# The main loop of a Mamba and mixture-of-experts kernel written out as a straight program on five engines

## The diff under test

The hardware loop over the 8 sequences becomes a Python loop on all five engines, so each engine's program holds the 128 turns one after the other, with constants where the loop's register stood. Three tests that told a loop turn from the prologue by the type of the turn number now test its value; VectorE's counter for its own order is no longer kept by round. The order of the operations on each engine stays as it was.

```diff
 # sync (DMA issue)
-                if not isinstance(p, int):
+                if p >= 2:
                     sp.wait_ge(S["dbx_done"], 2 * p)
-            with sp.Fori(0, BATCH) as b:
+            for b in range(BATCH):
                 for half in range(2):
                     for pr in range(PAIRS):
                         c = b * 2 + half
 # gpsimd
-            with pool.Fori(0, BATCH) as b:
+            for b in range(BATCH):
 # scalar
-                    if not isinstance(g, int):
+                    if g > 0:
                         act.wait_ge(S["B_stored"], 16 * g)
-            with act.Fori(0, BATCH) as b:
+            for b in range(BATCH):
 # tensor
-            with pe.Fori(0, BATCH) as b:
+            for b in range(BATCH):
 # vector
-                if not isinstance(g, int):
+                if g > 0:
                     dve.wait_ge(S["dbx_done"], (g - 1) * STATE + 2)
-            PER_CHUNK = KD * TAPS - 1 + 1
-            with dve.Fori(0, BATCH) as b:
-                with chain.turn(b, BATCH, 2 * PER_CHUNK + PAIRS):
-                    for half in range(2):
-                        for pr in range(PAIRS):
+            for b in range(BATCH):
+                for half in range(2):
+                    for pr in range(PAIRS):
...
```

More of the change, by code:

```diff
@@ new lines, in _ @@
+            for b in range(BATCH):
+                for half in range(2):
+                    for pr in range(PAIRS):
+                        c = b * 2 + half
+                        u = c * PAIRS + pr
+                        g, ahead = c + 1, 1 - half
+                        scan0_of(u, pr * 2, half)
+                        if pr == 1:
+                            gate(c, ahead)
+                        scan1_of(u, pr * 2 + 1, half)
+                        if half == 0:
+                            keep_last(u, pr * 2)
+                        hidden_stats(u)
+                        times_C(u, pr * 2 + 1, 1, half)
+                        hidden_norm(u)
+                        times_C(u, pr * 2, 0, half)
+                        if pr == CONV_TURN - 1:
+                            convolve(g, 0)
+                        if pr == CONV_TURN:
+                            convolve(g, 1)
+                            pad_left(half == 0)
+                        if pr == BC_TAKEN:
+                            bc_residue(g, ahead)
+                        if pr == BC_TAKEN + 2:
+                            bc_lowest(g, ahead)
+                        if pr == DT_TAKEN + 1:
+                            finish_dt(g, ahead)
```

## The program it belongs to

```python
def mamba(x):                                   # state 16, 4 taps
    x_ssm, x_gate = split(x @ W_in + b_in)
    x_conv = silu(causal_depthwise_conv(x_ssm))
    Bm, Cm = split(x_conv @ W_bc + b_bc)
    dt = softplus(x_conv @ W_dt + b_dt)
    # for each time step: h = h * exp(dt * A) + (dt * xt) * Bt ;  y = sum_n h * Ct + xt * D
    y = scan(...) * silu(x_gate)
    return layernorm(y @ W_out + b_out + x)

def experts(x):                                 # 8 experts, the 2 best of each token
    h = gelu(layernorm(x @ w1 + b1))
    return layernorm(sum_top2(h @ w2 + b2) + x)

xn = layernorm(x)
return x + mamba(xn) + experts(xn)
```

## The kernel as it stood

| what | before |
|---|---|
| time, median of 3 runs | 1953.91 us (1951.15 to 1957.84) |
| the profiled execution's own time | 1955.46 us |
| its span | 1953.7 us |
| instructions in the span | 30,672 |
| TensorE busy (matmul) | 1618.4 us, 83% |
| VectorE busy | 1556.1 us, 80% |
| ScalarE busy | 1462.6 us, 75% |
| GpSimd busy | 970.7 us, 50% |
| mean granted TensorE clock | 0.915 |

### Profiler output for the unedited kernel

The page is one execution under the profiler, slowest core; times in us unless marked ns, Lnnn a source line. Parts: engine busy times, 40 slices in busy tenths (PEclk is TensorE's granted clock), DMA queues, the critical chain, the costliest instruction groups (busy, mean ns, idle before and its releaser), DMA issues.

```text
span 1953.7 us, 30672 instructions
## 1 busy us (share of the span) xinstructions
PE 1618.4 (83%) x6978; PEld 989.5 (51%) x6979; DVE 1556.1 (80%) x2529; ACT 1462.6 (75%) x2553; POOL 970.7 (50%) x563
## 2 busy tenths in 40 slices
PE   5665738988998898989889988999798899976799
PEld 4343414655555555555555555565555556543344
DVE  4544439998999889888989998899899899931797
ACT  3333327987979698888879896989798788956576
POOL 2645465655656456556546564655565555522000
PEclk9766668999999999999999999899999999989799
DMA  7974563333333333333333333333333333322884
GB/s 240 288 280 175 185 239 100 92 93 90 88 90 85 96 81 100 94 89 90 91 88 85 95 90 90 80 101 90 78 103 88 92 80 97 85 52 37 274 273 152
DMA packets 182902, 235.23 MB, mean 120 GB/s; under 512 B 45865, under 2 KB 148524, under 8 KB 182719
## 3 DMA queue, kind: packets, MB, share of 16 engines
q1 hardware_dynamic: 141234, 171.83, 29.1%
q0 software_dynamic: 26160, 36.06, 10.0%
q10 hardware_dynamic: 15328, 25.20, 3.7%
HBM read 149.33 MB, written 83.70 MB: 119 GB/s over the span
## 4 chain that ended last, share of the span: by engine, by line
DVE 26%; PE 24%; ACT 23%; issue 17%; ACTq 3%; another core or an unknown queue 2%; DMA 1%; SPq 1%; DVEq 1%; POOL 1%; POOLq 0%
DVE area L1276 6%; DVE area L1289 5%; ACT area L660 4%; DVE area L1306 4%; PE psX L975 3%; PE psH L965 3%; ACT L699 3%; ACT psD L654 3%; DVE area L1285 3%; ACT L702 2%; ACT h_T L694 2%; DVE more L1338 2%; PE psY L996 2%; PE psY L1140 2%
## 5 line engine op out<-in xcount | busy, mean ns | idle before, releaser
L539 POOL TENSOR_TENSOR area<-area,more 128x1024 f32<-128x1024 f32 x258 | 604.3, 2360 | 607.5 <-DVE area L1285 321.7
L1306 DVE TENSOR_TENSOR area<-area,psD 128x1024 f32<-128x1024 f32 x256 | 311.4, 1216 | 0.0
L965 PE MATMUL psH<-w_sb,ffn_xT 128*128 x544 | 279.4, 637 | 7.3 <-ACT ffn_xT L670 5.6
L975 PE MATMUL psX<-w_sb,h_T 128*128 x1088 | 275.0, 398 | 0.8 <-ACT y_out L676 0.8
L516 POOL DMA_INDIRECT expert_d<-y_out,meta x139 | 222.8, 1603 | 83.8 <-ACT y_out L676 57.5
L996 PE MATMUL psY<-ident,area 128*128 128x128 f32 x2048 | 251.0, 276 | 0.0
L975 PEld LDWEIGHTS psX<-w_sb,h_T 128*128 128x128 f32 x1088 | 211.7, 198 | 62.5 <-issue 33.4
L660 ACT ACTIVATE area<-area,A_sb 128x512 f32<-128x512 f32 x258 | 171.6, 712 | 90.0 <-DVE area L1285 49.3
L996 PEld LDWEIGHTS psY<-ident,area 128*128 128x128 f32 x2048 | 222.4, 141 | 13.7 <-issue 0.6
L694 ACT ACTIVATE h_T<-psT,be_T,g_T 128x128 f32<-128x128 f32 x540 | 202.5, 459 | 26.4 <-PE psT L955 26.2
L654 ACT ACTIVATE psD<-area,A_sb 128x512 f32<-128x512 f32 x258 | 178.0, 690 | 39.0 <-POOL area L528 12.2
(11 more groups left out here) (188 smaller groups left out, 2578.5 us busy)
## 6 DMA issues: line engine op xcount, KB each, us to landing
more<-B_rows_d SPq DMA_DIRECT2D x130, 512.0 KB, 4.0
xin<-sorted_x SPq DMA_DIRECT2D x137, 128.0 KB, 2.0
more<-ssm_d SPq DMA_DIRECT2D x18, 512.0 KB
area<-xnT_d SPq DMA_DIRECT2D x17, 512.0 KB
mamba_d<-mo_stage SPq DMA_DIRECT2D x17, 512.0 KB, 2.8
area<-L_attn_x SPq DMA_DIRECT2D x8, 1024.0 KB
xnT_d<-w_sb ACTq DMA_DIRECT2D x16, 512.0 KB, 3.9
expert_d<-area ACTq DMA_DIRECT2D x8, 1024.0 KB
```

Source lines behind the costliest of these rows:

```text
L539: pool.tensor_tensor(inflow[:, k], dtx, B_rep[par][:, k].rearrange("p (a t) -> p a t", a=1).to_broadcast([P, KD, CHUNK]), ALU.mult).then_i ...
L965: nc.tensor.matmul(psH[:, :], ffn_xT[:, k, :], w1_sb[:, bass.ds(e, 1), k, :].rearrange("p o h -> p (o h)"), start=(k == 0), stop=False)
L975: nc.tensor.matmul(psX[:, DIM:2 * DIM], h_T[:, buf, k, :], w2_sb[:, bass.ds(e, 1), k, :].rearrange("p o d -> p (o d)"), start=(k == 0), st ...
L1306: V.tensor_tensor(h, h, C_rep[k].rearrange("p (a t) -> p a t", a=1) .to_broadcast([P, KD, CHUNK]), ALU.mult).then_inc(S[f"hC{k}_done"], 1)
```

## On the chip

The kernel now needs 2.7% less time.

The straight program takes 1906.10 us (median of 10 runs, 1902.26 to 1919.07) against 1958.21 us of the kernel before in the runs beside it (10 runs, 1950.06 to 1978.45; the three runs shown ahead had a median of 1953.91). The ratio is 0.9731, 95% interval 0.9697 to 0.9765, so 52 us were saved.

What follows compares the result with a forecast made beforehand. No single engine was taken to bound the main stage: waits hop between VectorE, ScalarE and TensorE. Savings of 42 us at round ends, 3 at the exit and 4 for constants sum to 49, giving 1905 us, range 1882 to 1924.

Steps and rivals of the forecast that it cites:

- That a round's end costs about 6 us, and seven of them 42: At loop round ends in the main stage: a crossing chunk takes 92.5 us against 86.5, worth 6.0 each, 42 for seven.
- That it is TensorE's jump: At a round's end: TensorE idles 4.07 us before the next turn's transposes, read as its jump back and instruction fetch.
- That the jump costs because of the fetch: At a round's end: the 4.07 us gap includes fetching the loop's first instructions; the straight program has no jump.
- 3 us at the loop's exit: At the loop's exit: of the eighth wait, 11.3 us, 3 us counted as saved, part being real waiting.
- 4 us for constants in place of register arithmetic: Over the 128 turns: constants replacing register arithmetic save an estimated 4 us, little where engines wait for each other.
- The way to the other side, that straight code is not fed in time: Fetching stalls TensorE 0.6 us in each of 128 turns, adding 77 us: 1982 us; chance of over 0.3% slower 0.06.
- the main term: At the seven round ends inside the main stage: 6.0 us saved per round, 42 us in all.

## Review

### Why the prediction was right

The main cause of the 52 us: at each of the seven loop ends inside the main stage the engines jumped back to the start of their 16 turns and stood still before they went on, most likely while the first instructions were fetched anew. TensorE stood idle longest, 3.9 to 5.9 us; ScalarE's jump and (most likely) VectorE's added to it. Chunks of 8 turns that cross a round's end took 92.8 us before and 85.9 after; chunks inside a round took 86.4 and 86.5. So what was gained between the first gate and the last, 46.6 us, was gained at the ends (48.7 us there, 2.1 us lost in the other chunks).

- **That a round's end costs about 6 us, and seven of them 42.** Right in kind and a little small: in the two traces it is 92.8 less 85.9, so 7.0 us, and 48.7 us for seven. The forecast took one end and its two neighbours; the mean of all seven ends, by their neighbours, was already 6.4.
- **That it is TensorE's jump.** The largest part, but not the whole, and this is the step that was told too simply. With TensorE alone written out the kernel took 1928.0 us, 31 us less than before (ratio 0.9832, 0.9799 to 0.9865), and chunks across an end still took 88.8 us. With all engines but TensorE written out it took 1947.7 us, 11 us less, though its main stage was 24.7 us shorter and began 18.9 us later in its trace. At the seven ends alone the traces give 28.5 us to TensorE's program, 16.9 to the others without it, 48.7 to all together. The rest sat a few us ahead of the place that was looked at: ScalarE idle for 1.3 us in the turn before (L654), VectorE late by 1.6 us for its scan (L1276). With TensorE, ScalarE and GpSimd straight the kernel took 1924.6 us, with TensorE, VectorE and the DMA issue straight 1920.7 us; only all together give 1906.1. The two smaller waits lie beside each other, so taking away one saves little as long as the other stands. The sum came out nearly right because it was taken from the chunk's whole length, which holds all the jumps, not from TensorE's gap.
- **That the jump costs because of the fetch.** Supported, but not isolated. That it is the jump back over the whole body, two runs show: with loops of one round on TensorE, which jump to the next instruction or not at all, the kernel took 1910.9 us and no gap showed, and with four rounds in place of eight it took 1928.1 us and only the three ends that were left were long. For the fetch speaks the queue q8, whose packets of code, 16 KB each, follow TensorE's loop: 80 with eight rounds, 76 with eight rounds on TensorE alone, 69 with four, 59 wherever TensorE has no loop or loops of one round, so 2.4 to 3.3 more for each jump. They come at the right place: inside a round of the kernel before a packet comes every 20 to 30 us, but around the first round's end they start at 472.15, 475.17, 480.72 and 485.31 us, and TensorE stood idle from 475.60 to 479.67. The packet in this gap took only 1.16 us, though, and TensorE went on 3.3 us after its end (3.3 to 4.2 us at all seven ends). What fills that time stays open, and a jump back to code that is still at hand was not run. The Trainium skill, "Runtime: NRT & Kernel Launch", section "Instruction fetch mechanics", says that prefetch is sequential and that a taken branch to code that is not at hand must wait for its fetch; the extra packets at the ends agree with that. The Trainium skill, "Advanced Engine Details and Errata", section "Control Flow Timing", gives about 108 ns for a compare-and-branch; the eight in the loops of one round would cost under 1 us by it (an estimate from that figure), too little for the runs to show.
- **3 us at the loop's exit.** Wrong, it is nothing: the last gate waits 11.47 us in the straight program as it waited 11.27 before. That wait is the real one for the last sum.
- **4 us for constants in place of register arithmetic.** Not settled. The mean chunk inside a round does not show it (86.4 us before, 86.5 after, with 2,304 instructions fewer in the whole program), but ScalarE waits up to 2.9 us in some chunks for something that the profile does not show, and that hides so small a sum. The shortest chunk inside a round took 85.4 us in each of the four kernels with VectorE and the DMA issue in a loop and 85.2 in each of the four with both written out. That is about 0.2 us for each of 16 chunks, so some 3 us (an estimate), which is near the forecast; whether it is the register arithmetic was not isolated.
- **The way to the other side, that straight code is not fed in time.** It did not come: no idle time of that kind appears before TensorE's matmuls in the 128 turns, and less code is fetched (1.59 MB against 2.13), since what a jump back throws away and fetches again is no longer fetched.

The forecast 1905 us is 1.1 us from the measured median. Part of that is luck: 3 us at the loop's exit were worth nothing, the 4 us for constants are not shown as such, and the main term was 7 us too small. Besides, the forecast took 49 us from 1953.9 us, while the kernel before took 1958.2 us in the runs beside the straight program, where 52 us were saved. The traces account for 46.6 us between first and last gate, the medians for 52.1; the difference of 5.5 us was not traced, and is smaller than the runs of either kernel differ among themselves (16.8 us of the straight one).

### What to carry to other kernels

Before writing a loop out, time the same stretch of work across a round's end and inside a round: the difference, times the jumps taken, estimates what the straight program can give (here seven times 6.4, so 45 us, against 52 measured). Count little for register arithmetic where engines wait for each other: here it was some 3 us at most (an estimate from the shortest chunks). Longer rounds gave a proportional part with a shorter program: half the rounds, so four of the seven jumps gone, gave 30.5 of the 52 us. Write out all engines that meet at the round's end, since one jump can hide behind another: with TensorE straight, adding ScalarE and GpSimd saved 3.4 us, adding VectorE and the DMA issue 7.3, and adding all of them 21.9.

### What was not expected of the hardware

- The jump is dearest on TensorE: 3.9 to 5.9 us of idle time before, 3.8 to 4.4 us with the other engines straight, 3.6 to 3.9 us with four rounds. It is mostly paid twice: in the 9 us around the end of one such gap the granted clock was 0.63, and four transposes took 1.08 or 1.09 us instead of 0.60 at six of the seven ends (0.63 us at the other). On ScalarE the idle time was 1.3 us for each end before and with TensorE alone straight, and 2.2 us where TensorE, VectorE and the DMA issue were straight (15.7 us in seven).
- The start of the main stage varies by more than the cost of one jump. In the straight program's profiled execution the eight writes of pad rows (L356) were issued over 26.71 us, before over 8.69; the first gate came 16.3 us later:

```profile
256.76 8.69 SPq L356 DMA_DIRECT2D sorted_x<-xin  x8
```

```profile
259.67 26.71 SPq L356 DMA_DIRECT2D sorted_x<-xin  x8
```

  The same was seen with all but TensorE written out (29.05 us), but not in the two other kernels whose DMA issue is straight (8.65 and 9.23 us). What slows these issues stays open; it was not isolated.
